# Layers 2 to 4 of a graph network with transposed scores, 384 queries at a time

**Trace summary.** One profiled execution on the slowest core, in us unless ns is written; L12 is line 12 of the kernel. 1 busy time (PEld: TensorE's weight loads), 2 busy tenths in 40 slices (PEclk: granted clock), 3 DMA queues, 4 the chain that ended last, 5 costly groups with the idle time before them and its releaser, 6 DMA issues.

```text
span 3114.7 us, 60321 instructions
## 1 busy us (share of the span) xinstructions
PE 2970.7 (95%) x17784; PEld 2565.3 (82%) x17784; DVE 2089.6 (67%) x5587; ACT 1527.6 (49%) x3643; POOL 533.2 (17%) x708
## 2 busy tenths in 40 slices
PE   4999989999999998999999999999999999999999
PEld 3777778888888887888888887888888878888887
DVE  7888966667777766555555545666666647676766
ACT  4677746666666652344444443444444434444444
POOL 4555624333333321000000010000000000000000
PEclk9999999999999998999999999999999999999999
DMA  4545441222222231222323231232323413333332
GB/s 156 164 148 166 147 157 55 77 70 83 86 86 86 86 137 39 98 102 97 115 91 121 91 119 61 97 104 95 105 93 107 134 36 100 101 99 101 99 101 65
DMA packets 139656, 317.42 MB, mean 102 GB/s; under 512 B 14016, under 2 KB 105792, under 8 KB 122944
## 3 DMA queue, kind: packets, MB, share of 16 engines
q1 hardware_dynamic: 139584, 316.53, 30.6%
HBM read 278.99 MB, written 37.49 MB: 102 GB/s over the span
## 4 chain that ended last, share of the span: by engine, by line
PE 78%; DVE 10%; issue 5%; ACT 5%; DMA 1%; POOL 0%; DVEq 0%; ACTq 0%; SPq 0%; POOLq 0%
PE ps L513 23%; PE ps L694 23%; PE ps L516 12%; PE ps L503 11%; PE ps L681 2%; PE ps L654 2%; PE ps L658 2%; DVE turned_lo L1000 2%; ACT turned_hi L735 2%; DVE row L1083 2%; ACT row L774 1%; DMA row_in<-in_adj 1%; PE ps L629 1%; PE ps L525 1%; DVE stat L1207 1%
## 5 line engine op out<-in xcount | busy, mean ns | idle before, releaser
L513 PE MATMUL ps<-values,turned_hi 128*128 128x512 f32 x2990 | 1146.7, 416 | 2.5 <-DVE turned_lo L1000 2.4
L735 ACT ACTIVATE turned_hi<-ps 128x512 fp32r<-128x512 f32 (+1 forms) x923 | 524.8, 569 | 1074.2 <-PE ps L503 1007.2
L516 PE MATMUL ps<-values,turned_lo 128*128 128x256 f32 x2990 | 839.6, 281 | 0.0
L694 PE MATMUL ps<-keys,queries 128*128 128x512 f32 (+1 forms) x3276 | 783.1, 383 | 9.1 <-DVE queries L1327 8.3
L1000 DVE TENSOR_TENSOR turned_lo<-ps,turned_hi 128x512 fp32r<-128x512 f32 (+1 forms) x923 | 602.8, 654 | 251.3 <-ACT turned_hi L735 235.8
L694 PEld LDWEIGHTS ps<-keys,queries 128*128 128x128 f32 x3276 | 570.1, 189 | 138.6 <-issue 25.7
L513 PEld LDWEIGHTS ps<-values,turned_hi 128*128 128x128 f32 x2990 | 562.9, 188 | 112.6 <-DVE turned_lo L1000 13.7
L503 PE MATMUL ps<-ident,row 128*128 128x128 f32 x3380 | 523.7, 275 | 90.8 <-DVE row L1083 71.9
L516 PEld LDWEIGHTS ps<-values,turned_lo 128*128 128x128 f32 x2990 | 566.3, 189 | 0.0
L503 PEld LDWEIGHTS ps<-ident,row 128*128 128x128 f32 x3380 | 406.4, 142 | 170.2 <-issue 52.4
L1350 DVE TENSOR_SCALAR_CACHE_REDUCE row<-ps 128x512 f32<-128x512 f32 (+1 forms) x364 | 237.5, 652 | 227.8 <-PE ps L694 227.7
(11 more groups left out here) (141 smaller groups left out, 3534.0 us busy)
## 6 DMA issues: line engine op xcount, KB each, us to landing
row_in<-in_adj SPq DMA_DIRECT2D x130, 1024.0 KB, 5.3
row_in<-in_adj SPq DMA_DIRECT2D x130, 640.0 KB, 4.3
ht_mid<-new_ht SPq DMA_DIRECT2D x104, 128.0 KB, 2.3
ht_in<-ht_mid SPq DMA_DIRECT2D x104, 128.0 KB, 2.3
x_mid<-new_x SPq DMA_DIRECT2D x78, 128.0 KB, 1.7
h_mid<-new_h SPq DMA_DIRECT2D x52, 128.0 KB, 1.8
base<-x_mid SPq DMA_DIRECT2D x52, 128.0 KB, 2.6
base<-h_mid SPq DMA_DIRECT2D x52, 128.0 KB, 3.4
```

The lines of the kernel that those rows point to most:

```text
L513: pe.matmul(bank, turned_hi[j][:, i * P:(i + 1) * P], vals[:, jb, :, :].rearrange("p s d -> p (s d)"), start=(jb == 0), stop=False, skip_g ...
L516: mm = pe.matmul(bank[:, 0:D], turned_lo[j][:, i * P:(i + 1) * P], vals[:, jb, 0, :], start=False, stop=(jb == NB - 1), skip_group_check=True)
L694: mm = pe.matmul(score_ps[j][:, 0:w], q[k][:, i, :], keys[:, i, side_of_key, cols(c, w)], start=(i == 0 and q is query_hi and side_of_key ...
L735: act.activation(turned_hi[j][:, 0:width(c)], turn_ps[j][:, 0:width(c)], ACT.Copy)\
```

**Old kernel.**

- median of three runs: 3116.11 us
- span of the profiled execution: 3114.7 us
- TensorE busy: 2970.7 us (95%)
- VectorE busy: 2089.6 us (67%)
- ScalarE busy: 1527.6 us (49%)
- GpSimd busy: 533.2 us (17%)
- chain that ended last: PE 78%, DVE 10%, issue 5%, ACT 5%

**Task.**

```python
# layer 2
a = q @ k.T * scale + adj + adj
x = x + softmax(a, axis=-1) @ v            # q, k, v = h @ W.T + b
# layers 3 and 4, for each W in W_stack
Wh, Ws = jnp.split(h @ W, 2, axis=-1)
a = softmax(Wh @ Ws.T, axis=-1) * adj
h = leaky_relu(a @ Wh + h, 0.01)
x = x + h                                  # after layer 4
```

**Modification.** In layers 2 to 4 a score tile now stands as 128 keys by up to 384 queries (nine groups of three blocks, the last of two), and the exponentials are used as they lie by the product with the values, so no tile of weights is transposed; the product comes out transposed and is turned at the end of a group. The host lays out the transposed adjacency matrix, in pairs of key blocks. A layer is 117 such pairs. A ring of 18 pairs in SBUF holds scores, since the maximum of a group must be known first: it is kept element by element over the key blocks, turned, reduced, and spread to all partitions; GpSimd subtracts it from each pair. GpSimd also makes the low part of the weights. The sum of the exponentials is kept element by element by VectorE, and summed over partitions by a product with ones. The loops of the three layers are unrolled. The core of the diff, `p` being the pair multiplied and `q = p + 17` the pair scored:

```diff
+GB = [3] * 8 + [2]
+GW = [P * nb for nb in GB]
+MAXW = 3 * P
+STEPS = NB // 2
+PAIRS = GROUPS * STEPS
+LEAD = 17
+RING = 18
+ADJ_RING = 3
...
+        e_ps = ps[:, 5:7, 0:MAXW]
+        top_ps = ps[:, 7, 0:MAXW]
...
 TensorE
+            def scores(n, q):
...
+                for u in range(2):
+                    jb = 2 * step + u
+                    turn_free(n, ("score", q, u))
...
+                    for i in range(DC):
+                        pe.matmul(bank, keys[:, i, 0, of_j], q_hi[:, i, 0:GW[g]], start=(i == 0), stop=False)
+                        pe.matmul(bank, keys[:, i, 0, of_j], q_lo[:, i, 0:GW[g]], start=False, stop=False)
+                        mm = pe.matmul(bank, keys[:, i, 1, of_j], q_hi[:, i, 0:GW[g]], start=False,
+                                       stop=(i == DC - 1))
...
+            def multiply(n, p):
...
+                pe.wait_ge(*s.at("lo_done", p + 1))
+                hi, lo = wts_hi[:, p % 2], wts_lo[:, p % 2]
+                for u in range(2):
+                    jb = 2 * step + u
+                    for o in range(DC):
...
+                        pe.matmul(bank, values[:, jb, 0, of_d], hi[:, u, 0:wide], start=(jb == 0), stop=False,
+                        pe.matmul(bank, values[:, jb, 0, of_d], lo[:, u, 0:wide], start=False, stop=False,
+                        mm = pe.matmul(bank, values[:, jb, 1, of_d], hi[:, u, 0:wide], start=False,
...
 ScalarE
+            def evacuate(n, q):
+                wait_past(act, *s.at("lo_done", q - RING + 1))
+                for u in range(2):
+                    act.wait_ge(*s.at("score_mm", 2 * q + u + 1))
...
+                        act.activation(slot_of(q)[:, u], bank[:, 0:GW[q // STEPS]], ACT.Copy).then_inc(s["evac"], 1)
+            def exponential(n, t):
+                act.wait_ge(*s.at("subbed", t + 1))
+                if n == 2:
+                    act.activation(slot_of(t), slot_of(t), ACT.Exp, scale=2.0).then_inc(s["exp_done"], 1)
+                    return
+                wait_past(act, *s.at("summed", t))
+                act.activation(e_ps[:, :, 0:GW[t // STEPS]], slot_of(t), ACT.Exp).then_inc(s["exp_done"], 1)
+            def hi_part(n, t):
+                if n == 2:
+                    act.wait_ge(*s.at("exp_done", t + 1))
+                else:
+                    act.wait_ge(*s.at("weighed", t + 1))
+                wait_past(act, *s.at("multiplied", t - 1))
+                act.activation(wts_hi[:, t % 2, :, 0:GW[t // STEPS]], slot_of(t), ACT.Copy).then_inc(s["hi_done"], 1)
+            def attend(n):
+                for p in range(-LEAD, PAIRS):
...
+                    if 0 <= p + 1 < PAIRS:
+                        hi_part(n, p + 1)
+                    if n > 2 and q < PAIRS:
+                        evacuate(n, q)
+                    if step == STEPS - 3 and 0 <= g + 1 < GROUPS:
+                        max_copy(n, g + 1)
+                    if 0 <= p + 2 < PAIRS:
+                        exponential(n, p + 2)
...
 VectorE
+            def top_of(n, q, u):
+                dve.wait_ge(*s.at("evac", 2 * q + u + 1))
...
+                dve.tensor_tensor(so_far, so_far, scores, ALU.max).then_inc(s["top"], 1)
+            def weigh(n, t):
+                dve.wait_ge(*s.at("adj_in", 16 * (t // ADJ_RING + 1), t % ADJ_RING))
+                dve.wait_ge(*s.at("exp_done", t + 1))
+                dve.tensor_tensor(slot_of(t), e_ps[:, :, 0:GW[t // STEPS]],
+                                  adj_ring[:, t % ADJ_RING, :, 0:GW[t // STEPS]], ALU.mult)\
+                   .then_inc(s["weighed"], 1)
+            def add_up(n, t):
...
+                dve.wait_ge(*s.at("exp_done", t + 1))
+                if n == 2:
+                    total, part_of = e_ps[:, :, 0:wide], slot_of(t)
+                else:
+                    total, part_of = acc[:, g % 2, :, 0:wide], e_ps[:, :, 0:wide]
...
+                dve.tensor_tensor(total, total, part_of, ALU.add).then_inc(s["summed"], 1)
+            def attend(n):
+                for p in range(-LEAD, PAIRS):
...
+                    if g >= 1:
+                        if 0 <= step - 1 < GB[g - 1]:
+                            result(n, g - 1, step - 1)
...
+                    if n > 2 and 0 <= p + 1 < PAIRS:
+                        weigh(n, p + 1)
+                    if n == 2 and q < PAIRS:
+                        evacuate(q)
+                    if q < PAIRS:
+                        top_of(n, q, 0)
+                    if 0 <= p + 1 < PAIRS:
+                        add_up(n, p + 1)
+                    if q < PAIRS:
+                        top_of(n, q, 1)
+                    if step == STEPS - 4 and 0 <= g + 1 < GROUPS:
+                        reduce_tops(n, g + 1)
+                    if q % STEPS == STEPS - 1 and q // STEPS + 1 < GROUPS:
+                        query_lo_part(n, q // STEPS + 1)
...
 GpSimd
+            def lo_part(n, t):
+                pool.wait_ge(*s.at("hi_done", t + 1))
+                nc.gpsimd.tensor_tensor(wts_lo[:, t % 2, :, 0:wide], slot_of(t),
+                                        wts_hi[:, t % 2, :, 0:wide].bitcast(F32), ALU.subtract)\
+                  .then_inc(s["lo_done"], 1)
+            def subtract_top(n, t):
...
+                nc.gpsimd.tensor_tensor(slot_of(t), slot_of(t), top_m[:, None, 0:GW[g]].broadcast_to((P, 2, GW[g])),
+                                        ALU.subtract).then_inc(s["subbed"], 1)
+            def attend(n):
+                for p in range(-LEAD, PAIRS):
+                    if 0 <= p + 1 < PAIRS:
+                        lo_part(n, p + 1)
+                    if 0 <= p + 3 < PAIRS:
+                        subtract_top(n, p + 3)
...
```

More of the change, by code:

```diff
@@ new lines, with __init__, __getitem__, at @@
+class Layer:
+    def __init__(self, n, semaphores):
+        self.n, self.semaphores = n, semaphores
+        self.before = {name: sum(per.get(m, 0) for m in range(2, n)) for name, per in PER_LAYER.items()}
+    def __getitem__(self, name):
+        return self.semaphores[name]
+    def at(self, name, count, ring=None):
+        semaphore = self.semaphores[name] if ring is None else self.semaphores[name][ring]
+        return semaphore, self.before[name] + count if count > 0 else 0
+def turn_order(n):
+    order = [("query", 0, o) for o in range(DC)]
+    for p in range(-LEAD, PAIRS):
+        g, step = divmod(p, STEPS)
+        q = p + LEAD
+        if q < PAIRS:
+            order += [("score", q, u) for u in range(2)]
+        if step == STEPS - 4 and 0 <= g + 1 < GROUPS:
+            order.append(("top", g + 1, 0))
+        if step == STEPS - 3 and 0 <= g + 1 < GROUPS:
+            order.append(("max", g + 1, 0))
+        if q % STEPS == STEPS - 1 and q // STEPS + 1 < GROUPS:
+            order += [("query", q // STEPS + 1, o) for o in range(DC)]
+        if g >= 1:
+            if step < GB[g - 1]:
+                order.append(("out", g - 1, step))
+            if n < 4 and 0 <= step - H_STEP[n] < GB[g - 1]:
+                order.append(("h", g - 1, step - H_STEP[n]))
+    order += [("out", GROUPS - 1, k) for k in range(GB[-1])]
+    if n < 4:
+        order += [("h", GROUPS - 1, k) for k in range(GB[-1])]
+    return order
@@ L65, in wait_past @@
+H_STEP = {2: 3, 3: 2}
+TURN_ORDER = {n: turn_order(n) for n in (2, 3, 4)}
+TURN_OF = {n: {use: t for t, use in enumerate(TURN_ORDER[n])} for n in (2, 3, 4)}
 def wait_past(engine, semaphore, value):
@@ L284, in graph_layers, with turn_bank, prep_bank, slot_of @@
         phases[1]["h_piece"] = [sem(f"h_piece{i}") for i in range(4)]
+        late_sems = {name: sem(f"late_{name}") for name in PER_LAYER if name not in ("adj_in", "ht_rest")}
+        late_sems["adj_in"] = [sem(f"late_adj_in{k}") for k in range(ADJ_RING)]
+        late_sems["ht_rest"] = [sem(f"late_ht_rest{k}") for k in range(2)]
+        layers = {n: Layer(n, late_sems) for n in (2, 3, 4)}
+        out_ps = ps[:, 0:2, 0:MAXW]
+        e_ps = ps[:, 5:7, 0:MAXW]
+        top_ps = ps[:, 7, 0:MAXW]
+        def turn_bank(n, use):
+            return ps[:, 2 + TURN_OF[n][use] % 3, :]
+        def prep_bank(unit):
+            return ps[:, 5 + unit % 3, :]
+        def slot_of(p):
+            return ring[:, p % RING, :, 0:GW[p // STEPS]]
+        def staged(g):
+            return ring[:, (PAIRS - RING + g) % RING].rearrange("p u n -> p (u n)")\
+                .rearrange("p (b c n) -> p b c n", c=DC, n=P)
+        def split(row, g):
+            return row.rearrange("p (b n) -> p b n", n=P)
+        query_at, key_at = 0, D
+        def value_at(n):
+            return 2 * D if n == 2 else 0
+        def prep_units(g):
+            return [("key", 0), ("key", 1)] + [("value", k) for k in range(0, GB[g], 2)]
+        UNIT0 = [4 * g for g in range(GROUPS)]
         block = ctx.enter_context(nc.Block())
@@ L290, in alone @@
         def alone(engine):
-            engine.wait_ge(consts_in, 16)
+            engine.wait_ge(consts_in, 32)
         def wait_adj(engine, s, half, k, c):
@@ L483, in _ @@
```

(247 more changed lines are left out.)

711 lines of the change are left out of this document (371 added, 340 removed).

**After the run.** New time over old: 1.0048, so close to no change.

| | before | after |
|---|---|---|
| median | 3116.54 us | 3131.01 us |
| span of the profiled execution | 3114.7 us | 3127.7 us |
| TensorE busy | 2970.7 us | 2853.4 us |
| GpSimd busy | 533.2 us | 1740.9 us |

The kernel became slower by 14.5 us: ratio 1.0048, 95% interval 1.0034 to 1.0062. The forecast was 34 us slower.

What follows compares the result with a forecast made beforehand. The matrix engine was taken as the bound before, and a 5.0 us round trip per pair as the bound after in layers 3 and 4. 3116 less 105 (layer 2) plus 140 (layers 3 and 4) gave about 3150 us, range 3040 to 3250.

Steps and rivals of the forecast that it cites:

- The 103 us: Matrix engine, each of layers 2 to 4: removing 676 transposes of weight rows at 153 ns each saves about 103 us.
- The 0.4 us: Layers 3 and 4, round trip per pair: hand-overs and sources in SBUF raise 4.6 us to an estimated 5.0 us.
- Work once per group: Layers 3 and 4: results, maxima and queries once per group add about 50 us to the 500 us of 100 pairs.
- The scores of the 17 pairs ahead of the first product: Start of layers 3 and 4: scores of 17 pairs made ahead take 35 us, with 10 more for filling.
- The last 17 pairs: End of layers 3 and 4: 46 us, as GpSimd passes twice over each pair, 1217 ns for 512 columns.
- Layer 3 loses 70 us: Layer 3: 640 us after against 570 before, so 70 us lost, and the same in layer 4.
- layer 2 gains 105: Layer 2, without the loop: about 520 us after against 625 before, so 105 us gained.
- The matrix term: Layer 2: matrix work of 486 us, including new output transposes and column sums, at 4.15 us for each of 117 pairs.
- The forecast of the other side: Layers 3 and 4: loop steps overlap, the matrix engine stays the bound, about 520 us each, 2910 us total; chance of faster 0.30.

**Why the forecast had the direction right and the size wrong.**

The main cause of the measured outcome: in layers 3 and 4 the new order of the work makes a closed circle over ScalarE and VectorE for each pair of key blocks: multiply by adjacency, high part of the weights, evacuation of a score block, running maximum, running sum, exponential, next multiplication. It takes 4.68 us, while the 24 products of a pair, which start 0.173 us apart, take 4.16 us. So the transposes that were saved do not show, and attention grew from 585.0 to 609.9 us and from 593.0 to 624.7. In layer 2, which has no such circle, it fell from 598.1 to 550.2. This is shown: cutting the circle on ScalarE alone (evacuation ahead of the high part) took the whole kernel from 3131.0 to 3043.1 us, cutting it on VectorE alone (sum ahead of maximum) to 3039.3, both 2.4% below the kernel before.

What failed in the forecast is its sum, in three terms: the circle was put at 5.0 us a pair and measured 4.68; taking away the transposes was to free 84 us of TensorE's time in a layer and freed 54 in layer 2; and the times before, from which gains and losses were counted, were windows that held the wrong pieces.

Point by point:

- *The bound before is the matrix engine, and the change takes the transposes from it: 103 us a layer, of which 19 come back as other work, so 84 less.* Right in kind: layer 2 ran at TensorE's pace (447.75 of 448.30 us busy where scores and products overlap). Too large as a size: in layer 2's attention TensorE's busy time fell from 585.1 to 531.2 us, 54 less, and in the whole program by 117. The 103 us count 153 ns a transpose, from the time in which one was recorded as running. But they run into each other and into the product behind them, as in the kernel before:

```profile
2200.73 0.60 PE L503 MATMUL ps<-ident,row 128*128 128x128 f32 x4
2201.09 0.48 PE L513 MATMUL ps<-values,turned_hi 128*128 128x512 f32 x1
```

  Four of 0.27 us each end after 0.60 us, so they start 0.11 us apart; by that, an estimate, 676 of them are worth about 74 us.
- *The circle costs about 5.0 us a pair, 4.6 of work and 0.4 of hand-overs and operands in SBUF.* Right as a mechanism, too large as a size: 4.68 us. The durations were right: 953, 822, 486, 557, 953 and 822 ns forecast, means of 954, 846, 481, 563, 944 and 816 ns measured. The 0.4 us came from no row, and the circle shows 0.07 over its recorded durations: handing over to another engine left gaps of 0.03 to 0.10 us, and instructions that follow each other on one engine started before the earlier one had ended (the evacuation 0.75 us after the start of the 0.84 us high part), which gave most of it back. On 100 pairs the 0.32 us are 32 us a layer.
- *Work once per group (results, maxima, queries) adds 50 us to the 100 pairs.* It was about 37 in layer 3: 505 us measured less 468 for 100 circles.
- *The scores of the 17 pairs ahead of the first product cost 45 us with the filling, the last 17 pairs 46 us, for GpSimd's two passes.* The first was 47.9 us in layer 3. The last took 57.1 us there and 64.1 in layer 4, 7 of these behind the last product. GpSimd's passes do set the step in a part of them, 2.48 us a pair of 512 columns, which became 2.08 with the subtraction all but left out; but as a whole they still took 56.6 and 59.3 us then. Not in the sum were the results of the group before, one wait of 4.0 us for an adjacency transfer in layer 3, and the way of the last pair through all engines; how the 57 us divide among them was not tried.
- *Layer 3 loses 70 us on a base of 570, layer 2 gains 105 on a base of 625.* Both bases were windows cut by eye. The 625 us held layer 3's preparation, 52.7 us; attention in layer 2 had taken 598. The 570 us missed the first 45 us of layer 3's attention and held 30 us of the next preparation; attention had taken 585. With the right bases and the forecast 520 and 640 us the same argument would have given 78 us gained and 55 and 47 lost, 24 in all instead of 35.
- *Layer 2 falls to 520 us.* It took 550: 47.8 ahead of the first product, 448.3 with both kinds, 54.1 at the end. The two ends were sized right together, 102 us where 520 less 100 pairs at 4.15 leaves about 105. The matrix term was too small: the 24 products of a pair take the forecast 4.15 us by themselves, and the queries, turned outputs and column sums, which were meant to be in it, came on top, 4.48 us a pair in all.
- *Left out:* the seam between layers 1 and 2. Before, the next preparation began at 1171.7 us, in the same microsecond as the last product, and the end of layer 1 ran under it. Now the loads of the weights and of the layer's input are issued behind the store of that block's result: TensorE does its first product of the preparation 27.8 us after layer 1's last product with values, and preparation ends 13.9 us later relative to that.

The errors had opposite signs: 57 us too much gained in layer 2, 45 and 38 too much lost in layers 3 and 4, 14 not seen at the seam. That the total came within 20 us is partly chance. The forecast of the other side, 2910 us if the steps of the circle overlap and every layer falls to about 520, did not come true either. With the circle cut on ScalarE the kernel stood at 3043: attention took 550 us in layer 2, where TensorE is the bound, 571 in layer 3 and 576 in layer 4. The 520 had the same matrix term that was too small.

The seam, from the timeline of the kernel after: the store of the last block, the first load of weights, the loads of the layer's input and the first product of the preparation, which waited 17.17 us, at the last for that input:

```profile
1181.40 0.43 SPq L519 DMA_DIRECT2D ht_mid<-new_ht  x1
1183.26 0.39 SPq L609 DMA_DIRECT2D weights<-in_w_q  x1
...
1185.23 7.85 SPq L623 DMA_DIRECT2D ring<-ht_mid  x9
...
1197.75 4.99 PE L883 MATMUL ps<-ring,weights 128*128 128x384 f32 x8 [17.17 <-DMA ring<-ht_mid]
```

**What to carry to other kernels.**

When work moves off a saturated engine, write down for one step of the pipeline the order of issue of every engine and look for a circle through their waits: its length is a bound, whatever the busy shares say (here no engine was above 93% in the stretch, and swapping two calls on one engine was worth 88 us). The durations can be taken from instructions of other widths, as here to within 3%, but for TensorE take the distance between starts, since recorded durations overlap. A buffer of 18 pairs does not help where an engine's own order makes an early step wait behind a late one. Cut the stages of a profile at instructions, not at round times, before taking a base from them.

**What the runs showed of the hardware.**

GpSimd's passes over SBUF hold up VectorE's instructions that read two operands from SBUF. The leaky ReLU of 256 columns took 425 ns in the kernel before, where GpSimd was idle in layer 3, 1118 ns in the kernel after, and 425 ns again when GpSimd's subtraction was all but left out; VectorE's wider instructions with one operand in PSUM took 954 and 955 ns with and without it. The kernel after shows in layer 4 that it is the overlap that counts:

```profile
2618.74 1.85 POOL L1980 TENSOR_TENSOR ring<-ring,top_m 128x768 f32<-128x768 f32 x1
2619.79 1.08 DVE L1805 SCALAR_TENSOR_TENSOR x_g<-x_g 128x256 f32<-128x256 f32 x1
2620.90 0.42 DVE L1811 TENSOR_TENSOR x_g<-x_g,h_g 128x256 f32<-128x256 f32 x1
```

The leaky ReLU starts inside GpSimd's pass and ends 0.28 us behind it; the addition that follows also reads two operands from SBUF, meets no pass, and takes 0.42 us. The Trainium skill, SBUF — State Buffer, section "Who interferes with whom", says that a VectorE instruction with two SBUF inputs contends with a GpSimd instruction that reads SBUF, and one with at most one SBUF input does not, outside VectorE's two-port modes; this case's trace agrees, with the numbers above. By the busy time that comes back without the subtraction its price here is about 20 us in layer 3 and 19 in layer 4, the second cost of giving the maximum's subtraction to GpSimd alone.
